# Routed experts on one core: the residual adds of GpSimd placed behind its scattered writes

## The chip, the cores and the metric

The kernel runs on one core of a Trainium2 chip. The metric is the device time of one execution in microseconds (us), the median of the runs shown. TensorE (PE), VectorE (DVE), ScalarE (ACT), GpSimd (POOL) and SyncE (SP, which here only issues DMAs) each work through an instruction list of their own and wait for each other through semaphores. Every engine runs its list strictly in the order written.

## The reference, cut to what matters

Two layers act on x of shape (8, 128, 256). Each has an attention part and a feed-forward part of routed experts; the first of the four is a decaying sum over the context, and each result is added to x. The change lies in the second part: attention, whose output is xa, and the first set of experts, E = 8, K = 2 of them for each of 1024 tokens. In short:

```python
x = o @ wo + residual                # xa
residual = x
h = rmsnorm(x, ff_ln_w)
logits = h @ gate_w
top_vals, top_idx = top_k(logits, 2)
gates = softmax(top_vals)
for e in range(8):
    ye = silu(h @ w1[e]) * (h @ w3[e]) @ w2[e]
    out += sum(gates * (top_idx == e)) * ye
return out + residual                # and the layer adds this to its own x
```

So the layer's new x is the old x, plus xa, plus the experts' results. The term "x plus xa" needs nothing of the experts.

## The kernel before

Five stages run one behind the other, with a barrier of all engines between them: wkv_stage, attention_stage, experts0_stage, cross_stage, experts1_stage. What they hand on stays in SBUF in the object `Kept`: `k.x1` (x, 128 partitions by 8 blocks of 256; the profile calls it x), `k.xa` (the attention's output, same shape) and others. The order of the work is written out by hand, engine by engine; no scheduler moves anything.

experts0_stage is the one touched. Its entry is a chain of small steps:

1. GpSimd makes the inverse root of the mean square of each row of xa, `c_rrms` (L1090 to L1094).
2. GpSimd adds xa to x, in eight instructions of 128x256 (L1096). Each raises `base_done`, for which nobody waits. x is next read in cross_stage.
3. VectorE writes zeros (L1112), which SyncE sends over the slot table `x_slots` in HBM in four transfers (L921). VectorE then makes h (`h2`), eight instructions of 128x256 with xa and the weight row as inputs (L1116). TensorE transposes each of the eight blocks in two halves (L1002), ScalarE copies them out (L950), TensorE multiplies them by the gate weights (L1009, 32 products), ScalarE copies the logits out (L952).
4. VectorE picks two experts for each token and works out the slot of each (token, expert) pair (L1121 to L1165), TensorE counting in between. `slot_done` ends this.
5. GpSimd waits for `slots_clear` and `slot_done` and sends the rows of h to their slots with sixteen indirect DMAs (L1101). Each raises `sent`.
6. SyncE loads the weights of the first expert in seven pieces (L932, `c_w`) as soon as the experts' numbers are there, and the first tile of 256 slots (L940, `xs`) when all sixteen scatters have landed.

Then 15 tiles of 256 slots follow, each with 7 pieces of 128 of the inner dimension. All products are made of three passes (L91 to L93) of a high and a low part. ScalarE rounds a piece of the weights to its high part (L959, `c_w_hi`). GpSimd makes the low part of the columns for w1 and w3, 128x512, by a subtraction (L84 on POOL, `c_w_lo`; the function is `split_w`, L1102 to L1105, the helper `low`), VectorE that of w2 (L84 on DVE, 128x256). For the tile's rows TensorE transposes (L1044), ScalarE rounds (L963, `xT_hi`) and VectorE takes the low part (L84, `xT_lo`). The first product of a tile (L91 into `gu_ps`) waits for `xT_lo` and, through `w13_lo_done`, for GpSimd's split of its piece. SyncE loads a piece for the next tile only when the three parts of this tile's piece are split.

On GpSimd the list of the stage is therefore: the norm, the eight adds, the sixteen scatters, and then 105 splits.

Of the kernel before, what the change touches and what calls it, by code (L numbers as in the profile page):

```python
# [27 lines left out]
B = 8  # L28
# [53 lines left out]
def low(eng, out, x, high):  # L82

    return eng.tensor_tensor(out, x, high.bitcast(fp32), ALU.subtract)  # L84
# [732 lines left out]
def experts0_stage(nc, k, io):  # L817
# [4 lines left out]
    with Memory(nc) as m:  # L822
# [56 lines left out]
        base_done = s("base")  # L879
# [3 lines left out]
        def tiles(eng, step):  # L883

            step(0, 0)
            step(1, 1)
            with eng.Fori(1, TILES // 2) as i:
                step(2 * i, 0)
                step(2 * i + 1, 1)
            step(TILES - 1, 0)  # L890
# [13 lines left out]
        with nc.Block() as block:  # L904
# [182 lines left out]
            @block.gpsimd  # L1087
            def _(pool):

                pool.memset(power[:, :], -0.5).then_inc(rms_step, 1)  # L1090
                pool.memset(ones32[:, :], 1.0).then_inc(ones_set, 1)
                pool.tensor_scalar(mean_sq[:, :], k.ssq[:, :], 1.0 / C, LN_EPS, ALU.mult, ALU.add).then_inc(rms_step, 1)
                pool.wait_ge(rms_step, 2)
                pool.tensor_tensor(rrms[:, :], mean_sq[:, :], power[:, :], ALU.pow).then_inc(rms_step, 1)  # L1094
                for b in range(B):
                    pool.tensor_tensor(k.x1[:, b, :], k.x1[:, b, :], k.xa[:, b, :], ALU.add).then_inc(base_done, 1)  # L1096
                pool.wait_ge(slots_clear, 64)
                for n in range(2 * B):
                    pool.wait_ge(slot_done, 1)
                    pool.wait_ge(h2_done, n % B + 1)  # L1100
                    pool.indirect_dma_start(x_slots, bass.IndirectOffsetOnAxis(slot[:, n:n + 1], 0), h2[:, n % B, :],  # L1101
                                            None).then_inc(sent, 16)  # L1102
                def split_w(j, par):
                    for f in range(FB):
                        pool.wait_ge(w_hi_done, FB * j + f + 1)  # L1105
                        low(pool, w_lo[f][:, 0:4 * P], w[f][:, 0:4 * P], w_hi[f][:, 0:4 * P]).then_inc(w13_lo_done, 1)

                tiles(pool, split_w)
# [978 lines left out]
```

## Time and profile before

| | us |
|---|---|
| median of 3 runs | 968.63 (968.17 to 973.28) |
| the profiled execution's own time | 968.66 |
| its span | 966.9 |
| TensorE busy | 793.0 |
| VectorE busy | 652.1 |
| GpSimd busy | 490.9 |
| ScalarE busy | 433.8 |
| experts0_stage, entry to first product | 309 to 360.62 |
| first product to last | 360.62 to about 597 |

Times in the rows are counted from the start of the span. A row of a timeline gives start, duration, engine, line, operation, output <- inputs, the count of instructions that it merges and, in brackets, how long the engine had been idle and what released it. A merged row's duration runs from the start of its first instruction to the end of its last. "L84" is the line of the helper for low parts, so those rows are told apart by engine and tile. TensorE's weight loads (PEld) are rows of their own.

### The profile page before, as it was taken

To read this page: it belongs to the slowest core of one execution; us is meant where nothing else is said; L and a number is where in the kernel's file an instruction comes from. 1 tells how busy PE (TensorE), PEld (TensorE's weight loads), DVE (VectorE), ACT (ScalarE), POOL (GpSimd) and SP (SyncE) were. 2 spreads that over 40 slices of the span, in tenths; PEclk is the share of its full clock that TensorE was granted. 3 is DMA by queue.
4 is the path that set the end of the run, shared out by engine and by line. 5 is a ranking of instruction groups with operands and counts; after the bars stand their busy time and mean duration, and the time that the engine had idled before them with its cause. 6 is when DMAs were issued, how large, how long until landed. Compare 5 with 4: busy or idle time off the path is not lost. (4 is left out here: it accounts for less than half of the span.)

```text
span 966.9 us, 17028 instructions
## 1 busy us (share of the span) xinstructions
PE 793.0 (82%) x5187; PEld 705.2 (73%) x5203; DVE 652.1 (67%) x1249; ACT 433.8 (45%) x1121; POOL 490.9 (51%) x422
## 2 busy tenths in 40 slices
PE   4315899999997519999999996159976999999996
PEld 3113688888886419999999996037755888888885
DVE  7986566655654609999999995768875744444445
ACT  4743555555553125655555553158862322222220
POOL 2755653433433365656565653844523355555554
PEclk9756999999999559999999999569995899999999
DMA  5005000000000555767767661300001111111111
GB/s 182 0 0 171 1 1 1 1 0 0 0 0 22 217 213 158 222 202 217 212 205 215 206 211 41 97 1 1 0 2 45 34 49 49 43 49 43 44 38 44
DMA packets 43765, 78.22 MB, mean 81 GB/s; under 512 B 6224, under 2 KB 23760, under 8 KB 43728
## 3 DMA queue, kind: packets, MB, share of 16 engines
q1 hardware_dynamic: 37280, 68.98, 23.4%
q10 hardware_dynamic: 4912, 4.59, 1.4%
q0 software_dynamic: 1536, 4.20, 1.3%
q8 instruction: 18, 0.29, 0.1%
q14 instruction: 19, 0.16, 0.0%
HBM read 66.75 MB, written 11.01 MB: 80 GB/s over the span
## 5 line engine op out<-in xcount | busy, mean ns | idle before, releaser
L84 POOL TENSOR_TENSOR c_w_lo<-c_w,c_w_hi 128x512 fp32r<-128x512 f32 x105 | 140.0, 1334 | 97.3 <-ACT c_w_hi L959 96.3
L91 PE MATMUL gu_ps<-xT_hi,c_w_hi 128*128 128x256 f32 x420 | 121.2, 289 | 1.4 <-DVE xT_lo L84 1.4
L93 PE MATMUL gu_ps<-xT_hi,c_w_lo 128*128 128x256 f32 x420 | 119.8, 285 | 0.0
L92 PE MATMUL gu_ps<-xT_lo,c_w_hi 128*128 128x256 f32 x420 | 119.8, 285 | 0.0
L1899 DVE TENSOR_TENSOR e_gated<-e_ring,e_silu 128x512 f32<-128x512 f32 x48 | 33.1, 691 | 102.5 <-PE e_ring L93 102.5
L84 DVE TENSOR_TENSOR c_w_lo<-c_w,c_w_hi 128x256 fp32r<-128x256 f32 x105 | 99.7, 950 | 3.2 <-ACT c_w_hi L959 3.2
L1738 ACT ACTIVATE e_silu<-e_ring 128x512 f32<-128x512 f32 x48 | 28.7, 599 | 146.7 <-PE e_ring L93 146.6
L84 POOL TENSOR_TENSOR e_h_lo<-e_hid,e_h_hi 128x512 fp32r<-128x512 f32 x48 | 63.0, 1313 | 61.0 <-DVE e_h_hi L1964 61.0
L959 ACT ACTIVATE c_w_hi<-c_w 128x768 fp32r<-128x768 f32 x105 | 88.0, 840 | 9.1 <-ACT ys L968 9.1
L690 POOL TENSOR_TENSOR probs_n<-probs,rinv 128x512 f32<-128x512 f32 x32 | 33.3, 1042 | 107.1 <-DVE rinv L758 107.1
L91 PEld LDWEIGHTS gu_ps<-xT_hi,c_w_hi 128*128 128x128 f32 x420 | 81.7, 194 | 1.8 <-DVE xT_lo L84 1.8
L979 ACT ACTIVATE silu<-gu_ps 128x256 f32<-128x256 f32 x105 | 40.1, 382 | 94.9 <-PE gu_ps L93 94.9
L92 PEld LDWEIGHTS gu_ps<-xT_lo,c_w_hi 128*128 128x128 f32 x420 | 81.7, 195 | 0.0
L93 PEld LDWEIGHTS gu_ps<-xT_hi,c_w_lo 128*128 128x128 f32 x420 | 81.6, 194 | 0.0
L91 PE MATMUL e_ring<-e_yT_hi,up_hi 128*128 128x512 f32 x192 | 78.6, 409 | 0.0
L92 PE MATMUL e_ring<-e_yT_lo,up_hi 128*128 128x512 f32 x192 | 76.1, 396 | 0.0
L93 PE MATMUL e_ring<-e_yT_hi,up_lo 128*128 128x512 f32 x192 | 75.7, 395 | 0.0
L91 PE MATMUL ey_ps<-c_w_hi,c_h_hi 128*128 128x256 f32 x210 | 59.5, 283 | 0.3 <-DVE c_h_lo L84 0.3
L92 PE MATMUL ey_ps<-c_w_lo,c_h_hi 128*128 128x256 f32 x210 | 59.4, 283 | 0.0
L93 PE MATMUL ey_ps<-c_w_hi,c_h_lo 128*128 128x256 f32 x210 | 59.4, 283 | 0.0
L684 POOL TENSOR_TENSOR rot<-by_cos,by_sin 128x512 f32<-128x512 f32 x40 | 51.2, 1289 | 14.9 <-DVE by_sin L745 14.0
L758 DVE RECIPROCAL rinv<-rsum 128x4 f32<-128x4 f32 x32 | 5.7, 179 | 78.0 <-ACT probs L526 78.0
(299 smaller groups left out, 2480.1 us busy)
## 6 DMA issues: line engine op xcount, KB each, us to landing
c_w<-in_pack SPq DMA_DIRECT2D x105, 384.0 KB, 3.5
up_in<-in_up SPq DMA_DIRECT2D x24, 256.0 KB, 2.6
x_slots<-zeros SPq DMA_DIRECT2D x4, 960.0 KB, 8.0
xs<-x_slots SPq DMA_DIRECT2D x15, 256.0 KB, 3.4
y_slots<-ys ACTq DMA_DIRECT2D x15, 256.0 KB, 3.6
down_in<-in_down SPq DMA_DIRECT2D x24, 128.0 KB, 2.0
w_stage<-in_wo SPq DMA_DIRECT2D x4, 512.0 KB, 3.9
x<-in_x SPq DMA_DIRECT2D x2, 512.0 KB, 5.3
```

The lines of the kernel that those rows point to most:

```text
L84: return eng.tensor_tensor(out, x, high.bitcast(fp32), ALU.subtract)
L91: pe.matmul(out, sh, mh, start=first, stop=False, skip_group_check=True)
L92: pe.matmul(out, sh, ml, start=False, stop=False, skip_group_check=True)
L93: return pe.matmul(out, sl, mh, start=False, stop=last, skip_group_check=True)
L684: pool.tensor_tensor(rot[i][:, :, :], by_cos[i][:, :, :], by_sin[i][:, :, :], ALU.add).then_inc(rot_done, 1)
L690: pool.tensor_tensor(pn[g % 2][:, :, :], probs[g % 2][:, :, :], rinv[:, G0 * g:G0 * (g + 1)].unsqueeze(2).to_broadcast([P, G0, P]), ALU.mu ...
L758: dve.reciprocal(rinv[:, G0 * g:G0 * (g + 1)], rsum[:, G0 * g:G0 * (g + 1)]).then_inc(rinv_done, 1)
L959: act.activation(w_hi[f][:, :], w[f][:, :], ACT.Copy).then_inc(w_hi_done, 1)
L979: act.activation(silu[i][:, :], gu_ps[f % RING][:, 0, :], ACT.Silu).then_inc(silu_done, 1)
L1738: act.activation(silu[h][:, :], ring[2 * h][:, :], ACT.Silu).then_inc(silu_done, 1)
L1899: dve.tensor_tensor(gated[2 * par + h][:, :], ring[2 * h + 1][:, :], silu[h][:, :], ALU.mult).then_inc(gated_done, 1)
```

## The change

The loop of the eight adds is moved from ahead of the scatters to behind them, in GpSimd's list alone. No instruction is added or removed and no wait is changed.

```diff
                 pool.tensor_tensor(rrms[:, :], mean_sq[:, :], power[:, :], ALU.pow).then_inc(rms_step, 1)
-                for b in range(B):
-                    pool.tensor_tensor(k.x1[:, b, :], k.x1[:, b, :], k.xa[:, b, :], ALU.add).then_inc(base_done, 1)
                 pool.wait_ge(slots_clear, 64)
                 for n in range(2 * B):
                     pool.wait_ge(slot_done, 1)
                     pool.wait_ge(h2_done, n % B + 1)
                     pool.indirect_dma_start(x_slots, bass.IndirectOffsetOnAxis(slot[:, n:n + 1], 0), h2[:, n % B, :],
                                             None).then_inc(sent, 16)
+                for b in range(B):
+                    pool.tensor_tensor(k.x1[:, b, :], k.x1[:, b, :], k.xa[:, b, :], ALU.add).then_inc(base_done, 1)
                 def split_w(j, par):
```

GpSimd's list at the entry of experts0_stage, as it stood before (the helper's line L84 is `split_w`, x_slots<-h,slot a scatter):

```order
L1092 TENSOR_SCALAR c_mean_sq<-ssq 128x8
L1094 TENSOR_TENSOR c_rrms<-c_mean_sq,c_power 128x8 [waits c_rms]
L1096 TENSOR_TENSOR x<-x,xa 128x256 x8
L1101 DMA x_slots<-h,slot 3840x256 [waits c_h2,c_slot,c_slots_clear]
L1101 DMA x_slots<-h,slot 3840x256 [waits c_h2,c_slot] x15
L84 TENSOR_TENSOR c_w_lo<-c_w,c_w_hi 128x512 [waits c_w_hi] x14
```

and as it stands in the changed kernel:

```order
L1092 TENSOR_SCALAR c_mean_sq<-ssq 128x8
L1094 TENSOR_TENSOR c_rrms<-c_mean_sq,c_power 128x8 [waits c_rms]
L1099 DMA x_slots<-h,slot 3840x256 [waits c_h2,c_slot,c_slots_clear]
L1099 DMA x_slots<-h,slot 3840x256 [waits c_h2,c_slot] x15
L1102 TENSOR_TENSOR x<-x,xa 128x256 x8
L84 TENSOR_TENSOR c_w_lo<-c_w,c_w_hi 128x512 [waits c_w_hi] x14
```

The adds stood between the norm and the first scatter; they stand now between the last scatter and the first split of expert weights. The lists of the other four engines are unchanged.

## Rows read from the trace of the kernel before

**Rows 1.** The page: busy time by engine, and one group of DMA issues.
```profile
PE 793.0 (82%) x5187; PEld 705.2 (73%) x5203; DVE 652.1 (67%) x1249; ACT 433.8 (45%) x1121; POOL 490.9 (51%) x422
...
c_w<-in_pack SPq DMA_DIRECT2D x105, 384.0 KB, 3.5
```

**Rows 2.** Waits of TensorE, 307 to 400 us: us in total, times, longest.
```profile
PE gu_ps L1002 <- DVE h L1116: 7.4, 6, 6.5
```

**Rows 3.** Timeline of all engines, 310 to 320 us.
```profile
311.40 6.43 POOL L1096 TENSOR_TENSOR x<-x,xa 128x256 f32<-128x256 f32 x8
...
313.30 5.61 DVE L1116 SCALAR_TENSOR_TENSOR h<-xa,c_rrms,ff_w 128x256 f32<-128x256 f32 x8 [2.02 <-DMA ones<-in_ones]
...
313.84 0.69 PE L1002 MATMUL gu_ps<-ident,h 128*128 128x128 f32 x2 [6.52 <-DVE h L1116]
...
318.17 1.54 PE L1002 MATMUL gu_ps<-ident,h 128*128 128x128 f32 x6 [0.18 <-DVE h L1116]
...
319.50 6.83 PE L1009 MATMUL cnt_ps<-gate_w,h2T 128*128 128x8 f32 x32
```

**Rows 4.** Timeline of GpSimd, the first scatter.
```profile
333.38 1.23 POOL L1101 DMA_INDIRECT x_slots<-h,slot  x1 [15.54 <-issue]
```

**Rows 5.** Timeline, 352 to 361.3 us: from the last scatter to the first products.
```profile
352.77 0.96 POOL L1101 DMA_INDIRECT x_slots<-h,slot  x1 [0.30 <-issue]
353.76 3.70 POOL L84 TENSOR_TENSOR c_w_lo<-c_w,c_w_hi 128x512 fp32r<-128x512 f32 x3
355.18 1.39 SPq L940 DMA_DIRECT2D xs<-x_slots  x2
...
358.12 1.09 PE L1044 MATMUL xT_ps<-ident,xs 128*128 128x128 f32 x4 [18.37 <-DMA xs<-x_slots]
359.87 0.69 DVE L84 TENSOR_TENSOR xT_lo<-xT_ps,xT_hi 128x512 fp32r<-128x512 f32 x1 [17.79 <-ACT xT_hi L963]
...
360.62 0.58 PE L91 MATMUL gu_ps<-xT_hi,c_w_hi 128*128 128x256 f32 x1 [1.41 <-DVE xT_lo L84]
```

**Rows 6.** Stretches: sum, busy time (count) by engine, granted clock; and the last stage's start.
```profile
360.62:365.40 4.78, 4.78 (x22) 4.78 (x23) 1.37 (x4) 1.64 (x3) 0.62 (x1) 0.50 0.08 30
...
370.00:594.00 224.00, 224.00 (x1874) 224.00 (x1873) 212.59 (x420) 125.44 (x229) 132.32 (x99) 1.00 0.67 197
319.50:326.40 6.90, 6.84 (x33) 6.74 (x32) 0.00 (x0) 0.62 (x2) 0.00 (x0) 0.50 0.72 298
...
738.53:754.00 15.47, 15.47 (x60) 13.98 (x61) 9.09 (x43) 7.59 (x13) 2.17 (x2) 0.50 0.20 66
...
738.53 4.00 PE L1782 MATMUL e_ring<-ident,e_y 128*128 128x128 f32 x16 [7.48 <-DVE e_y L1905]
742.33 6.87 PE L1788 MATMUL e_acc<-e_gate_w,e_yT 128*128 128x32 f32 x32
```

**Rows 7.** Single lines and tiles: duration in ns min/median/max, first and last start.
```profile
L1096 POOL TENSOR_TENSOR x<-x,xa x8: 714/904/922, 311.4 to 316.9; 128x256 f32<-128x256 f32 x8
...
L1116 DVE SCALAR_TENSOR_TENSOR h<-xa,c_rrms,ff_w x8: 471/942/951, 313.3 to 318.4; 128x256 f32<-128x256 f32 x8
...
L1002 PE MATMUL gu_ps<-ident,h x16: 421/421/474, 313.8 to 319.3; 128*128 128x128 f32 x16
...
703.08 5.54 POOL L1521 TENSOR_TENSOR x<-x,bias_row 128x256 f32<-128x256 f32 x8
```

**Rows 8.** Tiles x_slots (all its DMAs) and c_w_lo, duration and landing min/median/max.
```profile
L921 SPq DMA_DIRECT2D x_slots<-zeros x4: 430/640/1526, 313.4 to 315.3; - x4
...
DMA to landing us min/median/max: 2.4/3.4/11.6
...
L84 POOL TENSOR_TENSOR c_w_lo<-c_w,c_w_hi x3: 1256/1262/1270, 353.8 to 356.2; 128x512 fp32r<-128x512 f32 x3
```

**Rows 9.** Timelines of ScalarE and SyncE, 355 to 378 us.
```profile
372.91 0.85 ACT L959 ACTIVATE c_w_hi<-c_w 128x768 fp32r<-128x768 f32 x1
...
356.86 17.64 SPq L932 DMA_DIRECT2D c_w<-in_pack  x7
```

## The prediction

> **What bounds the kernel now.** I read the page first. TensorE is busy 82% of the span, GpSimd 51% [rows 1], so over the whole run GpSimd is not the limit, and a share of busy time says nothing of this edit. It touches one engine's order at one place: the entry of the expert stage, from 309 us to about 361 us. So I went to that stretch. Of TensorE's waits there 7.4 us in six pieces are on h, the normalised rows [rows 2]. The timeline then shows one serial chain, in which TensorE works little:
>
> - VectorE makes h from 313.30, once the constants have landed, TensorE transposes it from 313.84, and the gate products (L1009) run from 319.50 [rows 3].
> - The routing ends with the slots, and the first scatter starts at 333.38. The sixteen scatters follow each other to 352.77 + 0.96 = 353.73 [rows 4, 5].
> - When the last has landed, SyncE loads the first tile (355.18), TensorE turns it (358.12, after 18.37 us idle), ScalarE rounds it, VectorE takes the low part (359.87 + 0.69 = 360.56), and the products of the first expert start at 360.62 [rows 5].
>
> From there TensorE is busy all 224.00 us of 370 to 594, at a granted clock of 1.00 [rows 6]. So whatever moves the start at 360.62 moves everything behind it by as much.
>
> **What the change removes.** The eight adds (L1096) run from 311.40 for 6.43 us, to 317.83. GpSimd then idles 15.54 us to the first scatter [rows 3, 4]. On GpSimd they are free today. They are not free for VectorE. The quickest add took 0.714 us, at a time when VectorE had not started; the median, most of it beside h, is 0.904. An h took 0.471 at the least and 0.942 at the median, twice as much [rows 7]. TensorE's pairs of transposes show the pace of h: the first starts at 313.84 and the sixth at 318.17, with a wait for h before each, so they are 4.33 / 5 = 0.87 us apart [rows 3]. Once the adds are over (317.83) the last pairs come in one block. So TensorE waits for h, and h waits for the adds.
>
> Without the adds an h costs 0.47 at most, and TensorE's own pace at the low clock is near that. Two rows tell it. Four of its transposes took 1.09 us with 0.421 the duration of one [rows 5, 7], so (1.09 - 0.42) / 3 = 0.223 from start to start. The sixteenth then starts at 313.84 + 15 x 0.223 = 317.2, where today it starts at 319.3 [rows 7]: 2.1 us earlier. And the last stage has the same pattern without adds beside it: sixteen transposes from 738.53, the products behind them from 742.33, 3.80 us later [rows 6]. Here that gives the gate products at 313.84 + 3.80 = 317.64 against 319.50: 1.86 us. **Gain at this step: 2.0 us**, between the two. If the adds were not what slows h, it is nothing.
>
> The Trainium skill ("SBUF — State Buffer", section "Who interferes with whom") says that a VectorE instruction with two SBUF inputs and a GpSimd instruction that reads SBUF exclude each other for a whole instruction. By that alone a pair would be 0.714 + 0.471 = 1.19 us apart, the rows give 0.87, and the gain would be larger than I take; the measured pace stands.
>
> Everything up to the scatters hangs on that start and on little else. The four clearing transfers go out at 313.4 to 315.3 and take at most 11.6 us from issue to landing, so they are in by 326.9 [rows 8], and the scatters now want them at 333.38 - 2.0 = 331.4. The clearing stays hidden by 4 us. Scatters, their pace of 1.27 us and the weight loads on SyncE's queue (behind the expert numbers) shift as a block. First scatter 331.4, last one over at 353.73 - 2.0 = 351.73. The low part of the first tile is then ready at 360.56 - 2.0 = 358.56.
>
> **What the change adds.** The adds now stand between the last scatter and the split of the expert weights (L84 on GpSimd, c_w_lo), which today starts at 353.76 and takes 3.70 us for three [rows 5]. It has slack: ready at 353.76 + 1.26 = 355.02 [rows 8], used at 360.62. The price of the adds with VectorE idle: eight adds of the same shape and engine (L1521) took 5.54 us [rows 7]; the most they could be by the adds' own rows is 8 x 0.922 = 7.4. I take 5.54, because VectorE was idle for 17.79 us before its operation at 359.87, and that one has one input in PSUM, where h has both in SBUF [rows 3, 5]. Then: 351.73 + 0.03 + 5.54 = 357.30, first split done 357.30 + 1.26 = 358.56. That is a tie with the low part of the rows. The second split is done at 359.8, and the second block of products (the first twelve end 2.6 us after they start, at the low clock, 0.22 each) wants it at 361.2. The third has as much room. **Cost on the path: 0 to 0.1 us**, for the hand-over from GpSimd; with 7.4 us of adds it would be 1.9.
>
> The cover is used up, though. The split's slack of 5.6 us pays for adds of 5.5. SyncE also reloads a weight buffer for the second tile only when its split is over: today the first such load goes at 356.86 [rows 9], afterwards at about 358.6, which is later against the products by 3.7 us. ScalarE rounds these weights from 372.91 today [rows 9], and a load takes 3.5 us [rows 1], so 372.91 - 2.0 - 358.6 - 3.5 leaves over 8 us. I cost that at nothing. Nobody waits for the adds themselves: x is next read in the following stage.
>
> **The sum.** -2.0 (h unblocked) + 0.1 (split a little late) = -1.9. Against the profiled execution's own 968.66 us (span 966.9) that is 966.8. The median of the runs is 968.63, so the same against it. That is -0.20%, well inside the 0.5% (4.8 us) that a measurement of this kernel can tell from no change; one of the three runs shown was itself 4.65 us above the median.
>
> **TensorE's clock** may blur the sum. The granted clock is 0.50, the half level (1.2 GHz), at the gate products and still in the first 4.78 us of the experts' products; later it is 1.00 [rows 6]. At the half level these go 4.78 / 22 = 0.22 us apart, at the full one 224.00 / 1874 = 0.12, so a microsecond at the half level does what the full one does in 0.55, and a rise that did not move with the start would take 2.0 x 0.45 = 0.9 us of the gain back. The later starts from idle can shift by as much either way. I put 1.5 us on each side for this.
>
> **Rivals.**
> A. *h does not speed up.* If 0.87 us is VectorE's own pace for h with this many operands, the chain stays, and the split decides: 353.76 + 5.54 + 1.26 = 360.56, again a tie: 968.7. Against it: the last h took 0.471, and the pairs bunch up just where the adds stop. For it: only one or two h ran without adds. Chance 0.06.
> B. *Slower: adds behind scatters are dear.* If the adds, standing directly behind sixteen indirect transfers, cost more than there, the split is late for the first products. Fully gained, it turns into a loss from 360.56 - 351.76 - 1.26 = 7.5 us for the eight, 0.94 each. At the scatters' own pace of 1.27 us [rows 5] they would take 10.2, the first split would be done at 351.76 + 10.2 + 1.26 = 363.2, 2.6 us late, and the time would be 971.3. Against it: the splits right behind the scatters, in the same place today, took 1.256 to 1.270 us, the three of them within 1% [rows 8]. The Trainium skill ("GPSIMD Engine Reference", "When to use GPSIMD") says that two of this engine's cores also generate the descriptors of the DMAs that it issues; the trace shows no trail of that behind the last scatter. Chance 0.06.
> C. *Much faster: the clock rises earlier.* With transposes back to back and the gate products behind them TensorE has no gap from 313.84 to 326.4. If that lifted the clock at the gate products (32 in 6.9 us, at most halved), the time would be about 3.4 us less again: 963.4. Against it: in 6.90 us of these products without a gap, and from 738.53 to 754.00 in the last stage, which begins with transposes and products of the same kind back to back, the clock stayed at 0.50 [rows 6]. The Trainium skill ("TensorE: Matmul & The Clock Gate", "What's actually happening") says that the throttle is the default and that activity releases it; by that the gate products should have lifted it, and the rows here speak against it. Chance 0.03.
>
> **How the numbers follow.** The forecast (-1.9, give or take the clock) has 0.85. It, A and most of B lie within 0.5% of 968.63. C and the lucky end of the clock give faster 0.03. B's far end and a median disturbed like the third run give slower 0.03. Same has 0.94. The range: 966.8 less 1.5 is 965.3; above it takes in A with the spread of an undisturbed run, 969.0 with a little room: 965.3 to 969.3. C and most of B are left out.
>
> **What would show it.** In the profile after: the adds directly behind the last scatter, 5.5 to 5.6 us in all, none over 0.75. Each h near 0.47, and the pairs of transposes 0.45 apart. The gate products start at 317.5 or so. The first scatter comes at 331.4, the first split is over near 358.6, and the first product starts within 0.15 us of it, at 358.7. GpSimd's wait before the first scatter grows to about 20 us. A first product behind 360.6 would make the prediction wrong, h still at 0.87 would make its reason wrong, and a rise of the clock that stays near 365.4 would show the clock's share.

## The result: 0.7% faster, and the profile after

| | before | changed |
|---|---|---|
| median of 7 runs each, us | 970.28 (968.17 to 973.28) | 961.34 (960.08 to 967.63) |
| ratio, 95% interval | | 0.993 [0.9911, 0.995] |
| profiled execution, us (span) | 968.66 (966.9) | 967.63 (965.8) |
| mean granted clock over the span | 0.904 | 0.903 |

The forecast was 966.8 with 965.3 to 969.3. The median lies 4 us under the range; the profiled execution, which is the slowest of the seven, lies inside it. The other six range from 960.08 to 966.63, and where the mean granted clock is 0.911 or more the time is at most 961.34. So one trace of the changed kernel can't explain the result. The first thing is to read that trace for what the edit itself did.

Timeline of the changed kernel's first trace, the entry of the expert stage; the stage's first instruction starts at 310.46, where it was 309.2 before (everything ahead of it is the same code; over all the traces of this document the stage starts between 308.1 and 311.0, so about 3 us of the scatter between executions arise ahead of it).

```profile
310.46 0.10 POOL L1090 MEMSET c_power<- 128x8 f32 x1 [9.12 <-POOLq L56]
...
314.73 3.25 DVE L1116 SCALAR_TENSOR_TENSOR h<-xa,c_rrms,ff_w 128x256 f32<-128x256 f32 x8 [2.14 <-DMA ones<-in_ones]
...
315.27 3.68 PE L1002 MATMUL gu_ps<-ident,h 128*128 128x128 f32 x16 [6.64 <-DVE h L1116]
...
318.74 6.84 PE L1009 MATMUL cnt_ps<-gate_w,h2T 128*128 128x8 f32 x32
...
332.61 1.23 POOL L1099 DMA_INDIRECT x_slots<-h,slot  x1 [19.88 <-DVE slot L1165]
```

Against [rows 3] the eight h take 3.25 us and not 5.61, the sixteen transposes are one block without a gap, and the gate products start 4.01 us after the first h where it was 6.20. GpSimd waits 19.88 us for the slots where it was 15.54 [rows 4]. At the other end, against [rows 5]:

```profile
351.96 0.96 POOL L1099 DMA_INDIRECT x_slots<-h,slot  x1 [0.30 <-issue]
352.94 5.48 POOL L1102 TENSOR_TENSOR x<-x,xa 128x256 f32<-128x256 f32 x8
...
358.39 2.49 POOL L84 TENSOR_TENSOR c_w_lo<-c_w,c_w_hi 128x512 fp32r<-128x512 f32 x2
...
359.02 0.69 DVE L84 TENSOR_TENSOR xT_lo<-xT_ps,xT_hi 128x512 fp32r<-128x512 f32 x1 [17.71 <-ACT xT_hi L963]
...
359.79 0.56 PE L91 MATMUL gu_ps<-xT_hi,c_w_hi 128*128 128x256 f32 x1 [1.44 <-DVE xT_lo L84]
```

The adds stand directly behind the last scatter. The first split is over at 358.39 + 1.25 = 359.6, half of the 2.49 us for two, the low part of the tile at 359.71, the first product starts at 359.79. The duration of single instructions, to be compared with [rows 7]:

```profile
L1102 POOL TENSOR_TENSOR x<-x,xa x8: 712/714/733, 352.9 to 357.7; 128x256 f32<-128x256 f32 x8
...
L1116 DVE SCALAR_TENSOR_TENSOR h<-xa,c_rrms,ff_w x8: 475/476/484, 314.7 to 317.5; 128x256 f32<-128x256 f32 x8
```

From the stage's first instruction to the first product the entry takes 359.79 - 310.46 = 49.3 us, where it took 360.62 - 309.16 = 51.5. That is 2.1 us, and the sum had said 1.9. What comes behind is unchanged (first product to next stage 239.6 us against 239.7, the next 135.6 against 135.7, the last 230.8 against 230.9). The part of the forecast that deals with h and the adds is all there, and it gives 2.1 of the nearly 9 us between the medians. The rest is what the experiments look for.

### The profile page after: what moved, and what is told of

Its sections match the earlier page's. It is cut to its first block and busy times, and to the rows that moved or that the text cites. A ratio compares the mean times of both kernels' runs of the same rounds, so it can differ in the third digit from the quotient of the medians.

```text
span 965.8 us, 17044 instructions
## 1 busy us (share of the span) xinstructions
PE 794.9 (82%) x5203; PEld 707.5 (73%) x5203; DVE 649.7 (67%) x1249; ACT 433.8 (45%) x1121; POOL 489.1 (51%) x422
## 5 line engine op out<-in xcount | busy, mean ns | idle before, releaser
L84 POOL TENSOR_TENSOR c_w_lo<-c_w,c_w_hi 128x512 fp32r<-128x512 f32 x105 | 139.7, 1331 | 92.0 <-ACT c_w_hi L959 90.9
L84 DVE TENSOR_TENSOR c_w_lo<-c_w,c_w_hi 128x256 fp32r<-128x256 f32 x105 | 99.9, 951 | 3.1 <-ACT c_w_hi L959 3.1
L84 POOL TENSOR_TENSOR e_h_lo<-e_hid,e_h_hi 128x512 fp32r<-128x512 f32 x48 | 63.0, 1313 | 61.1 <-DVE e_h_hi L1964 61.1
L84 DVE TENSOR_TENSOR c_h_lo<-hid,c_h_hi 128x256 fp32r<-128x256 f32 x105 | 56.4, 537 | 3.6
```

## The experiments

Two theories. **Clock:** the edit gives 2.1 us, and by taking the gaps out of h's transposes it also lets TensorE's clock rise in the entry in a part of the executions; that was rival C. **Place:** behind the scatters the adds do something more than wait.

### The changed kernel again, and the kernel before again

No edit. The changed kernel three more times, twice with several executions (same_a, same_c) and once with one (same_b), and the kernel before once (before_a).

> The changed kernel once more, for its spread and another trace. Its runs so far lie in two groups (960.1 to 961.3 and 965.2 to 967.6 us) at mean granted clocks of 0.911 to 0.915 and 0.903 to 0.907. Theory 1 (the edit gives 2.1 us, the rest is TensorE's clock, which in some executions rises or stays up in a stretch where in others it is at the half level): again two groups 4 to 6 us apart, the low one with the higher clock, and the entry of the expert stage (first instruction of the stage to first product) at 49.3 us in every trace. Theory 2 (the edit itself gives more than 2.1 us in some executions): in a run of the low group the entry, from 310.46 to 359.79 in the first trace, is shorter by some us at the same clock.

> The changed kernel a third time, for a trace. Theory 1: entry 49.3 us; total 960 to 968, and where it differs from the first trace of the changed kernel the granted clock differs in the same stretch. Theory 2: a total near 961 with an entry shorter than 49 us.

> The kernel before once more, for another trace. Theory 1: the entry of the expert stage takes 51.5 us again (309.16 to 360.62 in the first trace); the clock at the half level through the gate products and up to about 5 us into the experts' products; any difference in time to the first trace of the kernel before has its place in stretches where the granted clock differs.

> The changed kernel on the same chip as warm_few, for the comparison of medians and for how often the low group comes: 3 to 7 of the executions below 963.1 us (7 of 16 so far), none of the kernel before. If the clock of the entry were fixed by the kernel alone it would be all or none.

Measured: same_a 962.69 us median of 8 (ratio 0.9929 [0.9904, 0.9953]), same_b 959.74 in a single run, before_a 969.23, and same_c 964.65 median of 10 (0.9936 [0.9916, 0.9957]). Over all 26 executions of the changed kernel the times go from 959.7 to 969.4 with a median of 963.4, and 13 of them have a mean clock of 0.910 or more; those take 963.22 us or less, the others 963.60 or more. In same_c alone two of ten were below 963.1, fewer than the three to seven expected. The 73 executions of the kernel before that ran beside the experiments, on four occasions, go from 966.9 to 973.4, none of them above 0.905. "Two groups" was too simple, since there are executions between, at 0.907 or 0.908 and about 964, but the order of time is nearly the order of the clock. At one and the same mean clock, 0.904, the changed kernel has seven executions, at 965.2 to 966.6 us, and the kernel before 18, at 967.7 to 968.6: about the 2 us of the entry.

The trace of same_b (959.74, span 957.9) shows where. First its timeline of TensorE in the entry, and then its stretches, with sum, busy time and count by engine, granted clock, and the DMAs' share and GB/s:

```profile
313.32 3.67 PE L1002 MATMUL gu_ps<-ident,h 128*128 128x128 f32 x16 [6.65 <-DVE h L1116]
316.79 3.72 PE L1009 MATMUL cnt_ps<-gate_w,h2T 128*128 128x8 f32 x32
```

```profile
313.32:316.79 3.47, 3.46 (x16) 3.22 (x17) 2.72 (x7) 1.79 (x3) 0.00 (x0) 0.50 1.06 407
316.80:320.50 3.70, 3.70 (x33) 3.62 (x32) 0.00 (x0) 0.60 (x1) 0.00 (x0) 0.96 1.02 419
```

The transposes run at 0.50 as ever, without a gap, and as they end the clock goes to the full level (2.4 GHz). The 32 gate products take 3.72 us in place of 6.84. The entry takes 354.71 - 308.5 = 46.2 us, 2.9 to 3.1 less than in the other traces of the same program. So the expected 49.3 us in every trace fell, and the sign of theory 2, a total near 961 with a shorter entry, appeared; but theory 2 wanted it at the same clock, and the difference lies where the clock differs. "Lifted" stands from here on for a clock that rises at such a place where it otherwise stays at the half level. The last stage begins with the same pattern, sixteen transposes without a gap and 32 products, and in this trace it too is lifted, where [rows 6] have 4.00 and 6.87 us:

```profile
731.88:735.68 3.80, 3.80 (x17) 3.37 (x17) 2.21 (x7) 2.21 (x4) 1.31 (x1) 0.50 0.44 166
735.68:739.84 4.16, 4.16 (x34) 4.16 (x34) 2.48 (x4) 2.55 (x5) 0.00 (x0) 0.87 0.38 95
```

That stage is 228.5 us long, not 230.8, and the one between 134.7, not 135.6. With the 3.1 these make 6.3 us, less the 0.4 by which the experts' part is longer here: 5.9 us between this execution and the first trace of the changed kernel, besides a stage start that is 2.0 us earlier. The table gives the parts in the traces of the two kernels, each from the first GpSimd instruction of a stage or from the first expert product:

| trace | entry | experts | cross | last | span |
|---|---|---|---|---|---|
| before, first | 51.5 | 239.7 | 135.7 | 230.9 | 966.9 |
| before, second | 51.5 | 239.7 | 135.6 | 230.8 | 967.4 |
| changed, first | 49.3 | 239.6 | 135.6 | 230.8 | 965.8 |
| changed, same_a | 49.1 | 239.7 | 135.6 | 230.8 | 963.4 |
| changed, same_c | 49.2 | 239.6 | 135.6 | 230.9 | 964.3 |
| changed, same_b | 46.2 | 240.0 | 134.7 | 228.5 | 957.9 |

Only one trace of the changed kernel fell in a lifted execution. That the others of high mean clock have the lift at the same place is inferred from the clock and the time.

### The adds in GpSimd's idle time

```diff
+                pool.wait_ge(h2_done, B)
+                for b in range(B):
+                    pool.tensor_tensor(k.x1[:, b, :], k.x1[:, b, :], k.xa[:, b, :], ALU.add).then_inc(base_done, 1)
                 pool.wait_ge(slots_clear, 64)
...
-                for b in range(B):
-                    pool.tensor_tensor(k.x1[:, b, :], k.x1[:, b, :], k.xa[:, b, :], ALU.add).then_inc(base_done, 1)
                 def split_w(j, par):
```

> The eight adds behind the last h and ahead of the wait for the cleared slots, that is in GpSimd's idle time, neither beside h nor between the scatters and the splits. If all the edit gives is that h runs alone, this has the whole of it: h in 3.25 us, first product 49.2 to 49.35 us after the stage's start, and the same times as the change within 0.1 us at the same clock (the split, done at 359.65 in the changed kernel and needed at 359.79, would be early by over 5 us). If the place behind the scatters gives something of its own (another phase of weight loads or of the splits), this is slower than the change by 3 us or more.

Measured: median 965.34 us of 8 (960.0 to 967.53), ratio 0.9944 [0.9921, 0.9967]; in the trace the entry is 49.4 us (49.35) and h takes 3.25. On GpSimd (timeline):

```profile
317.89 5.50 POOL L1097 TENSOR_TENSOR x<-x,xa 128x256 f32<-128x256 f32 x8 [5.47 <-DVE h L1117]
352.76 3.70 POOL L84 TENSOR_TENSOR c_w_lo<-c_w,c_w_hi 128x512 fp32r<-128x512 f32 x3
```

The splits are over 5.5 us early here, and nothing comes of it. The median is 2.65 us above same_a's of the same occasion, but the intervals overlap, and at a mean clock of 0.904 both kernels have about 965.2 to 965.6. So the place behind the scatters has no part in the 2.1 us; for those it counts only that the adds are not beside h. How often the clock is lifted is another matter. One of the eight executions here is at 960.0 and 0.916, against five of the eight of same_a beside it, and 2.65 us is close to the 3 us that the other theory asked for. Whether the place of the adds has a part in how often the lift comes is not shown; eight executions are too few to tell.

### Held: the old order, with the gaps taken out

The kernel before, with TensorE waiting for the last h:

```diff
+                pe.wait_ge(h2_done, B)
                 for b in range(B):
                     pe.wait_ge(h2_done, b + 1)
```

> The kernel before (adds beside h, h every 0.87 us), but TensorE waits for the last h and then makes its sixteen transposes without a gap. Clock theory (a run of transposes without gaps lifts the clock in about half of the executions, and the gate products behind them then take 3.7 instead of 6.8 us): the transposes end 2.6 to 2.9 us later than in the kernel before, the entry of the stage takes about 54.2 us at the half level and 51.1 when lifted, and the times fall in groups again, with some executions below the slowest ones by 3 us or more at a clock of 0.91; the median is 970 to 973. Rival (the lift needs h to be early, or comes from the place of the adds): the clock stays at 0.50 in all of the entry, the times are 2.6 to 2.9 us above those of the kernel before at the same mean clock, and no execution is above 0.905.

Measured: 971.86 us median of 12 (964.91 to 974.49), ratio 1.0011 [0.9991, 1.0032]. Ten executions are at 968.7 to 974.5 with 0.898 to 0.903, two at 964.9 and 965.5 with 0.912 and 0.911, below all the 28 of the kernel before beside them (967.84 at the least). The trace (span 972.0) was not lifted, and its entry is 54.5 us (54.2 expected). Its transposes, without a gap, and its gate products:

```profile
321.01:324.49 3.48, 3.48 (x17) 3.48 (x18) 0.00 (x0) 1.79 (x3) 0.00 (x0) 0.50 1.02 426
324.49:331.30 6.81, 6.81 (x33) 6.73 (x32) 0.00 (x0) 0.60 (x1) 0.00 (x0) 0.50 0.27 112
```

Two of high mean clock against the rival's none speak for the clock theory, but two of twelve, with no trace among them, is weak, and not the half that was expected. Whether something besides the sixteen transposes without a gap decides how often the clock rises stays open.

### Paced: the new order, with the gaps put back

```diff
                     dve.scalar_tensor_tensor(h2[:, b, :], k.xa[:, b, :], rrms[:, b:b + 1], ff_w[:, :], ALU.mult, ALU.mult)\
                         .then_inc(h2_done, 1)
+                    dve.scalar_tensor_tensor(spare[:, b, :], k.xa[:, b, :], rrms[:, b:b + 1], ff_w[:, :], ALU.mult, ALU.mult)
```

> The changed kernel (adds behind the scatters), but VectorE repeats each h into a spare buffer, so that h comes only every 0.8 to 0.9 us, as in the kernel before, with GpSimd idle. Clock theory: TensorE has gaps of about 0.4 us between its pairs again, the clock stays at 0.50 through the gate products in all executions; the times are those of the kernel before within 0.5 us (966 to 973, median near 970) and no execution is above a clock of 0.906. Rival (the place of the adds gives something besides): the median stays below 967, or executions near 961 appear.

Measured: 970.13 us median of 12 (968.6 to 973.36), ratio 1.0001 [0.9987, 1.0015], mean clock at most 0.903. The adds are behind the scatters here and none is beside h, and the whole gain is gone. The stretch of the transposes, then of the gate products:

```profile
312.98:319.10 6.12, 5.39 (x18) 2.61 (x18) 5.88 (x15) 1.79 (x3) 0.00 (x0) 0.50 1.04 414
319.10:325.80 6.70, 6.70 (x33) 6.64 (x32) 0.00 (x0) 0.60 (x1) 0.00 (x0) 0.50 0.70 286
```

TensorE is busy 5.39 of 6.12 us, and by the mean clock no execution is lifted. The entry is 51.8 us.

### Twice: more transposes

Each pair of transposes is made twice, the extra pair into a bank that nobody reads, once in the kernel before and once in the changed one:

```diff
                     for c in range(CB):
+                        pe.transpose(y_ps[0][:, c, 0:P], h2[:, b, P * c:P * (c + 1)], k.ident[:, :])
+                    for c in range(CB):
                         t = pe.transpose(gu_ps[b // 2][:, b % 2, P * c:P * (c + 1)], h2[:, b, P * c:P * (c + 1)], k.ident[:, :])
```

> The kernel before, adds beside h as they were, but each pair of h's transposes is made twice, the extra pair into an unused bank. Four transposes take 0.86 to 0.89 us at the half level, which is the pace of h there (0.87), so TensorE has next to no gaps for some 7 us. Clock theory (a gapless run of transposes lifts the clock, the longer the surer): the clock is 1.00 for most of the gate products, which take 3.7 to 5 us; the entry is 48.5 to 50 us in place of 51.4 and the median 2 to 4 us BELOW that of the kernel before, with more work done. Rival (transposes do not count, or early h is needed): clock 0.50 throughout, entry 51.8 us or more, time 0.5 us above the kernel before.

> The changed kernel with each pair of h's transposes made twice: 32 transposes without a gap, up to 7.2 us at the half level. Clock theory: the clock rises before they end in nearly all executions, the gate products take 3.7 to 5 us in each, the entry is 48 to 50 us, and the spread at this place is gone: no execution at a mean clock under 0.905; median within 1.5 us of the changed kernel's. Rival: clock 0.50 throughout, entry 52.8 us, median 3.5 us above the changed kernel's.

Measured for the kernel before with doubled transposes: 965.72 us, 0.9956 [0.9938, 0.9973] of the kernel before, all six executions within 965.0 to 967.2, where the kernel before beside them spreads from 966.9 to 972.4. Sixteen instructions were added to the chain, the adds still stand beside h, and it is faster by 4.8 us, somewhat more than the 2 to 4 expected. The timeline and the stretches say why:

```profile
311.01 6.23 POOL L1098 TENSOR_TENSOR x<-x,xa 128x256 f32<-128x256 f32 x8
...
313.04 5.67 DVE L1118 SCALAR_TENSOR_TENSOR h<-xa,c_rrms,ff_w 128x256 f32<-128x256 f32 x8 [2.14 <-DMA ones<-in_ones]
...
319.38 3.64 PE L1011 MATMUL cnt_ps<-gate_w,h2T 128*128 128x8 f32 x32
...
314.11:317.60 3.49, 3.49 (x17) 2.89 (x17) 3.49 (x5) 0.60 (x1) 3.13 (x4) 0.51 1.05 413
317.60:323.02 5.42, 5.42 (x50) 5.33 (x48) 1.11 (x3) 1.79 (x3) 0.00 (x0) 1.00 1.03 427
```

h takes 5.67 us, about as in [rows 3] (5.61). But TensorE is busy 3.49 of the first 3.49 us of transposes, the clock then rises in their midst, and the gate products take 3.64 us. The entry is 48.4 us, 3.1 less than 51.5. The same in the changed kernel gives an entry of 48.1, median 966.68 of ten, 0.9963 [0.9948, 0.9977], 964.3 to 967.6. Two of the ten have a mean clock below 0.905 (0.904 and 0.901) where none was expected. The median is 3.3 us above the 963.4 of the changed kernel, where at most 1.5 was expected. The spread is small, but the executions at 960 are gone too: the entry of 48.1 lies between the changed kernel's 46.2 and 49.2, and the last stage is not lifted (230.8 us in both traces). That both come out alike in the entry although h needs 5.67 us in one and 3.26 in the other fits that TensorE's transposes and its clock set it.

### Keeping the clock up

Work that nobody reads in TensorE's idle time ahead of h, in two sizes, and each again with some ahead of the first products:

```diff
# warm_h
+                for i in range(36):
+                    pe.transpose(y_ps[0][:, i % 2, 0:P], k.ident[:, :], k.ident[:, :])
                 for b in range(B):
                     pe.wait_ge(h2_done, b + 1)
# warm_both: warm_h, and
+                pe.wait_ge(base_done, 1)
+                for i in range(16):
+                    pe.transpose(y_ps[0][:, i % 2, 0:P], k.ident[:, :], k.ident[:, :])
                 turn(0, 0)
+                for i in range(5):
+                    pe.transpose(y_ps[0][:, i % 2, 0:P], k.ident[:, :], k.ident[:, :])
# warm_few, in place of the 36
+                for i in range(5):
+                    pe.matmul(y_ps[0][:, :, :], k.ident[:, :], k.vals1[:, 0:2, :], start=True, stop=True, skip_group_check=True)
# warm_few_both: warm_few, two more of these ahead of turn(0, 0) and one of 256 columns behind it
```

> The changed kernel with 36 transposes of the identity into an unused bank ahead of h, in the 4.8 us in which TensorE waits for it, so that the clock, still at the full level then, does not fall. Clock theory: the clock is 1.00 through the transposes of h and the gate products, which take 3.7 us, in every execution; the entry is 45.5 to 46.3 us instead of 49.3, all executions lie in one group at 959 to 963, median near 961. Rival: the extra work delays h's transposes or the clock falls all the same: entry 49 us or more.

> warm_h and in addition 16 such transposes ahead of the first tile's and 5 behind them, in the idle time before the first products, started by the first add. Clock theory: the clock rises before or at the first products instead of 4.6 to 4.9 us into them, which gives up to another 2 us: median near 959. Rival: transposes ahead do not help there, the clock rises at the same time after the first product as before, and the time is that of warm_h or worse.

> The changed kernel with five wide products (512 columns, identity times a finished tensor, into an unused bank) in place of the 36 transposes of warm_h, where the constants that h waits for landed a microsecond later than in the changed kernel. Theory (the 36 instructions themselves disturbed the issue or landing of the constants): h starts 4.3 us after the stage's start as in the changed kernel, the clock stays at 1.00 to the end of the gate products, the entry is 45.5 to 46.0 us in place of 46.9, and the median is 1 us below that of warm_h, near 963. Rival (a busy TensorE or the clock delays them): h starts 5.4 us after the stage's start again, entry 46.9 us.

> warm_few and two wide products ahead of the first tile's transposes and one half as wide behind them. Theory: as warm_few, and the experts' products start at the full level or reach it within 2 us, experts' part 238.4 instead of 240 us; median 961 to 962, all executions within 958 to 966. Rival: the wide products delay the first tile's transposes (they would end after 357.3 by the changed kernel's times) and take back what the clock gives.

| kernel | median, us | ratio to before | entry | experts | last |
|---|---|---|---|---|---|
| warm_h | 964.47 (961.68 to 969.6) | 0.9953 [0.9936, 0.9971] | 46.9 | 240.1 | 232.4 |
| warm_both | 962.5 (961.61 to 965.34) | 0.9925 [0.9905, 0.9945] | 46.9 | 238.4 | 230.8 |
| warm_few | 964.4 (962.5 to 965.45) | 0.9935 [0.9917, 0.9953] | 47.2 | 240.0 | 232.5 |
| warm_few_both | 965.33 (963.88 to 965.97) | 0.9945 [0.9928, 0.9962] | 47.3 | 238.4 | 232.6 |

The entry does become short in all four traces, and the work ahead of the first products takes 1.6 us off the experts' part. But none of the four reached the median expected of it (near 961, near 959, near 963, 961 to 962), and only the experts' part of 238.4 came as expected. In warm_h the constants landed a microsecond late (h begins 5.4 us after the stage's first instruction, not 4.3, and 5.3 in warm_both); with five wide products instead of 36 transposes h begins at 4.3 again (4.1 in warm_few_both). TensorE is busy 4.12 us ahead of h in warm_h and 4.53 in warm_few, so the delay does not come with a busy TensorE but with the many instructions; how they hold up a DMA stays open. warm_few didn't gain that microsecond, because its clock did not last. From the gate products' start at 316.18:

```profile
313.13:316.18 3.05, 3.05 (x17) 1.68 (x17) 2.72 (x7) 1.79 (x3) 0.00 (x0) 1.00 1.01 384
316.18:318.50 2.32, 2.32 (x22) 2.32 (x21) 0.00 (x0) 0.60 (x2) 0.00 (x0) 0.92 1.03 430
318.60:321.25 2.65, 2.65 (x13) 2.55 (x12) 0.00 (x0) 0.00 (x0) 0.00 (x0) 0.50 1.04 426
```

The clock fell in the midst of the gate products, with TensorE busy all the time, and they took 5.07 us. And the last stage was about 1.6 us longer in three of the traces: there the clock fell for a while near the very end. These are the last 12.5 us of warm_h (clock 0.75), and then the last 10.8 us of the changed kernel's first trace (0.98), each in its own time:

```profile
950.00:962.50 12.50, 7.28 (x38) 6.78 (x37) 4.22 (x7) 0.00 (x0) 3.74 (x3) 0.75 0.25 84
```

```profile
955.00:965.80 10.80, 5.03 (x36) 4.46 (x36) 4.63 (x7) 0.00 (x0) 3.75 (x3) 0.98 0.30 99
```

So none of the four is shown to beat the change: warm_few and same_c, side by side, have 964.4 and 964.65, and the lowest, warm_both, has 0.9925 where the change itself has 0.993 and 0.9929 without the extra work.

### What holds h up

The changed kernel with 24 clears of a spare buffer where the adds stood before:

```diff
+                for b in range(3 * B):
+                    pool.memset(spare[:, b, :], 0.0)
                 pool.wait_ge(slots_clear, 64)
```

> The changed kernel with 24 clears of a spare buffer (128x256, write only, some 6.5 us in all) on GpSimd beside h, where the adds stood before. Theory (h is held up by GpSimd's reading: two inputs of h come from SBUF): h takes 3.25 us for the eight as when alone, TensorE's transposes are without gaps, entry 49.3 us. Rival (any GpSimd instruction on SBUF holds h up): h takes 5 us or more again, with gaps between the pairs.

Measured: 966.37 us in a single run (entry 49.4). Timelines of GpSimd and VectorE:

```profile
311.33 6.13 POOL L1097 MEMSET spare<- 128x256 f32 x24
...
313.44 3.26 DVE L1119 SCALAR_TENSOR_TENSOR h<-xa,c_rrms,ff_w 128x256 f32<-128x256 f32 x8 [2.21 <-DMA ones<-in_ones]
```

GpSimd is busy from 311.33 to 317.46 over all of h, and h takes 3.26 us as when alone. So GpSimd instructions that only write do not hold h up, while the adds, which also read, did. The Trainium skill ("SBUF — State Buffer", "Who interferes with whom") says that a VectorE instruction with two SBUF inputs contends with a GpSimd instruction that reads SBUF and not with one that only writes it, and the traces agree. By a whole-instruction exclusion a pair would have taken 1.19 us, and 0.87 was measured.

## Why the prediction was wrong

Step by step, with the first trace of the changed kernel, all times counted in the stage:

- **What bounds the kernel:** right. The start of the first product moved, and what is behind it moved with it (table above).
- **h unblocked, -2.0:** right. The transposes and gate products gained 2.2 us (4.01 against 6.20 from first h to gate products), with h at 0.476 and none slowed.
- **Clearing transfers, scatters, weight loads shift as a block:** right. GpSimd's wait grew to 19.88 us (about 20 was said).
- **The adds behind the scatters, 5.54, a tie with the low part of the tile, cost 0 to 0.1:** right; 5.48 us, none over 0.733, the first product 0.08 us behind the low part. The kernel with the adds ahead of the scatters has an entry of 49.35 us against 49.1 to 49.3, so the tie costs nothing.
- **The sum, -1.9:** 2.1 was measured, at an unlifted clock.
- **TensorE's clock, 1.5 us on each side, and rival C's chance of 0.03:** here it failed. The step priced only the moment at which the clock rises in the experts' products. It left the entry's own level as given, and gave rival C, which said in so many words that transposes back to back could lift the clock at the gate products, 3.4 us, a chance of 0.03. In the trace of same_b the lift gives 3.1 us in the entry, 2.3 in the last stage and 0.9 in cross_stage, less 0.4 behind the first product, so that this execution gains 2.1 + 5.9 = 8.0 us where the sum said 1.9; and 13 of 26 executions have the high mean clock that goes with it. The two rows put against C could not bear it: the gate products in [rows 6] followed transposes with gaps, which is the very thing that the edit takes away, and the last stage was one execution of something that comes in some executions and not in others. That stage has the pattern without a gap in the kernel before, too, so a lift there needs no edit; what the runs leave open is why none of the 73 executions of the kernel before shows a mean clock above 0.905, and whether it is chance that the high clock comes in 13 of 26 executions of the changed kernel, but in 1 of 8 with the adds ahead of the scatters and in 2 of 12 with the transposes held.
- **Rival A** (h does not speed up) and **rival B** (dear adds) fell.
- **The rule on the throttle:** the Trainium skill ("TensorE: Matmul & The Clock Gate", "What's actually happening") says that activity releases it, and this was on the right side after all. In the traces it was the transposes, and not the gate products, that did it: the clock rises in or at the end of transposes in same_b and twice_before, stays at 0.50 through 6.84 us of gate products in the changed kernel's first trace, and falls in the gate products in warm_few.
- **The chances:** the change came out faster by 0.7%, a case with 0.03, and the median of the seven executions hangs on how many of them are lifted. Over all 26 it is 963.4, also 1.9 us under the range.

Shown: gaps put back take the whole gain (paced), a longer run without gaps lifts the clock with the adds where they were (twice_before). Argued only: that each execution of the changed kernel with a high mean clock is lifted at the entry; one of them was traced. Not shown: what decides in which execution the clock rises. That cross_stage is shorter by 0.9 us too in same_b, warm_h and warm_few, and not in the two kernels with doubled transposes, is not explained either.

## What to carry to other kernels

Where a chain runs at the half level of TensorE's clock, a gap between its instructions can cost more than its own length: 2.1 us of waiting taken out gave 2.1 to 2.3 us in every trace and some 3 more in the one in which the clock then rose. So price such an edit twice, once at each level, and count a lift as a case with a real chance whenever the edit closes gaps; one trace can't rule it out, and traces of several executions and the mean clock of each run are what tells. And look what runs beside a VectorE instruction with two SBUF inputs: GpSimd work that looks free in its idle time took h from one in 0.40 us ((3.25 - 0.48) / 7) to one in 0.87.

## What was not expected of the hardware

Extra work made the kernel faster: sixteen transposes that nobody reads, in the kernel before, -0.44%, and in the trace it is the clock that gives it. The same program on the same chip has its clock lifted at one place in some executions and not in others: entries of 46.2 and 49.1 us, gate products of 3.72 and 6.83 us (same_b and same_a). TensorE busy without a gap did not keep the clock at the full level: through small plain products of 8 columns in warm_few it fell from the full to the half level within a stretch in which TensorE was busy 2.32 of 2.32 us, and stayed there while it was busy 2.65 of 2.65. And a clock that is lifted early can be followed by a fall elsewhere, as at the end of the last stage, 1.6 us, in three of four traces with work ahead of h; why it falls there is open.
